# Graph attention and slice attention on one core: two long VectorE operations cut into pieces of 512 columns

## What was changed

The prefold of 2048 columns is issued as four operations of 512 columns, each with its own increment of `prefolded`, and TensorE waits for each quarter ahead of the matmul that reads it. The scaling of ten slots goes by five groups of two slots (512 columns) instead of two groups of five (1280 columns); the eleventh slot stays a group of its own. The waits that count groups follow `NG`. Two of the groups are scaled ahead of the last step of `pack` and of the scores, three behind.

```diff
-GROUPS = ((0, 5), (5, 10), (10, 11))
+GROUPS = ((0, 2), (2, 4), (4, 6), (6, 8), (8, 10), (10, 11))
...
-                                sp.wait_ge(prefolded, i + 1)
+                                sp.wait_ge(prefolded, 2 * PAIRS * (i + 1))
...
-                                    if n == 2 * (FOLDS - 2 * PAIRS):
-                                        pe.wait_ge(prefolded, tile + 1)
                                     h = j - (FOLDS - 2 * PAIRS)
+                                    pe.wait_ge(prefolded, 2 * PAIRS * tile + 2 * h + side + 1)
...
-                            v.scalar_tensor_tensor(half[:, u, :], adj[:, u, 0:PAIRS * FW], 2.0 ** (16 * (FOLDS - PAIRS)),
-                                                   adj[:, u, (FOLDS - PAIRS) * FW:N], ALU.mult, ALU.max).then_inc(prefolded, 1)
+                            for side in range(2 * PAIRS):
+                                at = slice(side * 512, (side + 1) * 512)
+                                v.scalar_tensor_tensor(half[:, u, at], adj[:, u, at], 2.0 ** (16 * (FOLDS - PAIRS)),
+                                                       adj[:, u, (FOLDS - PAIRS) * FW + side * 512:(FOLDS - PAIRS) * FW + (side + 1) * 512],
+                                                       ALU.mult, ALU.max).then_inc(prefolded, 1)
...
                             if softens:
                                 scale(i - 2, 0)
+                                scale(i - 2, 1)
                             if scans:
                                 pack(i, 6)
                                 score_edges(i)
                             if softens:
-                                scale(i - 2, 1)
+                                scale(i - 2, 2)
+                                scale(i - 2, 3)
+                                scale(i - 2, 4)
                                 soften(i - 2, 9)
                             if i >= 3:
                                 add(i - 3)
                             if softens:
                                 soften(i - 2, 10)
-                                scale(i - 2, 2)
+                                scale(i - 2, 5)
```

## What the kernel has to compute

```python
# layer 0: x is 8192 x 256, adj 8192 x 8192 with about 9 nonzeros a row
h = (x @ W.T).reshape(n, H, D)                       # x is layer-normalised; H = 8, D = 32
s_src = jnp.einsum('nhd,hd->nh', h, a_src)
s_dst = jnp.einsum('nhd,hd->nh', h, a_dst)
attn = s_src[:, None, :] + s_dst[None, :, :] + adj_matrix[:, :, None] * We[:, 0] + be
attn = jnp.where((adj_matrix > 0)[:, :, None], attn, -jnp.inf)
attn = jax.nn.softmax(jax.nn.leaky_relu(attn, 0.2), axis=1)
x = x + jnp.einsum('ijh,jhd->ihd', attn, h).reshape(n, H * D) + x_normalised @ Wr.T + br
# then a second layer (slice attention with a small state-space model), which the change doesn't touch
```

## Where the time went without the edit

| | before |
|---|---|
| median of 3 runs | 2019.77 us (2016.3 to 2027.53) |
| the profiled execution | 2023.66 us, its span 2021.9 us |
| busy over the span | PE 83%, DVE 77%, ACT 61%, POOL 56% |
| prefold (L729), 128x2048, x64 | 146.1 us busy, 2283 ns each |
| scaling (L530), 128x1280, x128 | 190.3 us busy, 1488 ns each |
| indirect gather (L694), x640 | 793.9 us busy, 1240 ns each |
| matmuls of the fold from `adj` and from `half` (L596), x1024 and x512 | 486.9 us and 234.4 us busy |

### Profiler output for the unedited kernel

One profiled execution on the slowest core, in us unless ns is written; L12 is line 12 of the kernel. 1 busy time (PEld: TensorE's weight loads), 2 busy tenths in 40 slices (PEclk: granted clock), 3 DMA queues, 4 the chain that ended last, 5 costly groups with the idle time before them and its releaser, 6 DMA issues. The chain is left out here.

```text
span 2021.9 us, 25527 instructions
## 1 busy us (share of the span) xinstructions
PE 1688.0 (83%) x5952; PEld 1032.8 (51%) x5952; DVE 1563.6 (77%) x4603; ACT 1234.2 (61%) x1655; POOL 1139.1 (56%) x992
## 2 busy tenths in 40 slices
PE   6996899999999999999999998402238989985798
PEld 5783455555555555555555555302224444444677
DVE  4663899999999999999999999377636777754222
ACT  1336888888888888888888885000007888871000
POOL 1332788888888887778888887327502222220530
PEclk9998999999999999999999999656668999996799
DMA  4676888889888888888898885143133222110376
GB/s 117 194 256 233 338 334 342 340 339 341 342 340 341 341 340 340 342 341 342 341 344 340 341 341 175 31 174 112 33 108 118 81 76 98 57 64 20 93 201 184
DMA packets 136362, 466.76 MB, mean 231 GB/s; under 512 B 26142, under 2 KB 87675, under 8 KB 127735
## 3 DMA queue, kind: packets, MB, share of 16 engines
q1 hardware_dynamic: 88818, 360.36, 47.3%
q0 software_dynamic: 38224, 96.85, 14.5%
q10 hardware_dynamic: 9216, 8.39, 1.2%
HBM read 435.74 MB, written 51.25 MB: 241 GB/s over the span
## 5 line engine op out<-in xcount | busy, mean ns | idle before, releaser
L694 POOL DMA_INDIRECT near<-node_table,column x640 | 793.9, 1240 | 214.2 <-issue 195.3
L596 PE MATMUL p_f<-adj,fold_diag 128*128 128x512 f32 x1024 | 486.9, 611 | 17.5 <-DMA payload<-in_lane_up 15.6
L660 ACT ACTIVATE seen<-adj 128x8192 bf16<-128x8192 f32 x64 | 450.0, 7031 | 49.0 <-DMA adj<-in_adj 39.5
L665 ACT ACTIVATE seen<-adj 128x8192 bf16<-128x8192 f32 x64 | 448.9, 7015 | 0.1
L609 PE MATMUL p_o<-near,ident 128*128 128x256 f32 x1280 | 298.4, 389 | 0.0
L596 PEld LDWEIGHTS p_f<-adj,fold_diag 128*128 128x128 f32 x1024 | 186.3, 193 | 207.8 <-issue 178.6
L609 PEld LDWEIGHTS p_o<-near,ident 128*128 128x128 f32 x1280 | 243.8, 195 | 31.6
L596 PE MATMUL p_f<-half,fold_diag 128*128 128x512 f32 x512 | 234.4, 601 | 0.0
L1468 POOL TENSOR_TENSOR slice_sum<-slice_sum,sw 128x512 f32<-128x512 f32 x63 | 82.1, 1303 | 211.8 <-DVE sw L1346 204.4
L530 DVE TENSOR_TENSOR near<-near,w 128x1280 f32<-128x1280 f32 x128 | 190.3, 1488 | 0.1
L1386 ACT ACTIVATE ex<-logit,top 128x64 f32<-128x64 f32 x512 | 170.7, 337 | 1.2 <-issue 1.0
(11 more groups left out here) (295 smaller groups left out, 2764.7 us busy)
## 6 DMA issues: line engine op xcount, KB each, us to landing
adj<-in_adj SPq DMA_DIRECT2D x64, 4096.0 KB, 14.6
slice_weights_t<-sw_t SPq DMA_DIRECT2D x64, 256.0 KB, 2.0
wt<-slice_weights_t SPq DMA_DIRECT2D x64, 256.0 KB, 2.9
near<-node_table,column POOLq DMA_INDIRECT x640
node_table<-row_out SPq DMA_DIRECT2D x64, 132.0 KB, 3.3
residual_rows<-x_sb SPq DMA_DIRECT2D x8, 1056.0 KB, 5.4
resid<-residual_rows SPq DMA_DIRECT2D x64, 132.0 KB, 2.8
x_sb<-in_x SPq DMA_DIRECT2D x8, 1024.0 KB, 7.7
```

What stands on the lines that cost most here:

```text
L596: mm = pe.matmul(p_f[u][:, at], fold_diag[:, g * P:(g + 1) * P], src, start=j == 0, stop=j == FOLDS - PAIRS - 1)
L660: nc.scalar.activation(seen[:], adj[:, u, :], ACT.Sign, accum_out=count[:, tile:tile + 1]).then_inc(counted, 1)
L665: nc.scalar.activation(seen[:], adj[:, u, :], ACT.Abs, accum_out=total[:, tile:tile + 1]).then_inc(counted, 1)
L694: pool.indirect_dma_start(out=near[:, n * SLOTS + k, :], out_offset=None, in_=node_table, in_offset=bass.IndirectOffsetOnAxis(ap=by, axis= ...
```

## Forecast, written ahead of the run

VectorE was taken to bound the loop: six added instructions a turn at 0.07 us make 0.42 us, 27 us over 64 turns, with nothing gained from freed time. Predicted 2047 us, between 2034 and 2060, with chance 0.86 for slower.

## On the chip

New time over old: 1.0073, so slower.

The changed kernel takes 2034.59 us (2027.72 to 2038.01, 13 runs) against 2018.93 us for the kernel before, a ratio of 1.0073 with a 95% interval of 1.0059 to 1.0087: about 15 us slower, where 27 us had been forecast. The lines of after that answer to those shown of before follow.

A forecast was written before the change was run, and what follows sets the result against it.

The forecast's parts named there:

- What bounds the loop: Loop over 64 row tiles: VectorE sets the pace, its instructions without a gap, a turn taking 16.84 us.
- The price of an added instruction: Prefold and scaling on VectorE: about 0.07 us fixed for each of six added instructions, 0.42 us a turn.
- the freed time: GpSimd's gathers start earlier, freeing one to two microseconds a turn, which become GpSimd waits and don't shorten VectorE's list.
- the 99.1%: VectorE's busy share in the loop over 64 row tiles before the change, taken as sign that it sets the pace.
- The strongest way to the other side: GpSimd's gathers hold the turn, VectorE only looks full: 0.4 us a turn net gain, about 1994 us; chance of faster 0.05.

## Looking back

### Why the prediction was right in direction and 1.7 times too large

**What bounds the loop: right.** The forecast said that VectorE sets the pace of the loop over 64 tiles. It is 99% busy before and after, the turn grew from 16.81 to 17.07 us with VectorE's own list, and neither two gathers fewer nor one gather more changed the turn otherwise than through an operation of VectorE that a gather held.

**The price of an added instruction: right.** The forecast worked out 0.07 us for each, 0.42 us for the six of a turn, from the spacing of a long and a short operation in the timeline before. The four operations of the prefold take 2.409 us where the one took 2.202, the five of the scaling 3.017 where the two took 2.811: 0.069 us for each, 0.413 us a turn, 25 us over the 60 steady turns.

**The step that failed: the forecast put at nothing what the freed time does to VectorE. It said that the time freed on GpSimd doesn't shorten VectorE's own list, and turns into waits of GpSimd.** It does turn into waits (2.37 us a turn), but that had a second effect. Before the change GpSimd gathered without a pause, and one gather lay beside VectorE's shift of the 16 codes of each row; that shift was held until the gather ended in 50 of the 60 steady turns, 0.42 us instead of 0.17. After the change the gathers finish 0.76 us ahead of the shift. That gives back 0.15 us a turn, 9 us over the loop, against the 25 us that the added instructions cost. This, a difference of two terms of which the forecast had only the larger, is the main cause of the measured 15 us. With nothing changed but two gathers of GpSimd left out, the kernel before took 2008.4 us instead of 2021.19, and its turn fell from 16.81 to 16.66 us. One gather added to the changed kernel left the turn at 17.07 us in most turns, as the shift began 0.47 us into the last gather. With the shift also moved 0.13 us back in VectorE's list, the turn was 17.33 us; moved back without the further gather, 17.13.

The forecast said that VectorE's instructions follow one another without a gap, and reckoned as if none of them could become shorter. The held shift counts as busy time, so the 99.1% contained it. A sign of it stands in the timeline before: the same kind of operation on the same 16 elements took 0.42 us at one place and 0.17 us 0.45 us later.

**The strongest way to the other side** (a faster kernel, about 1994 us) was priced on the supposition that the gathers hold the turn. They don't: with nine gathers in place of eleven the gain was the 0.15 us of the held shift, not the 2.6 us of two gathers. But the thought behind it, that VectorE looks fuller than it is because of GpSimd, was nearer to the truth than the sum was; it needed the place where one engine holds the other.

**The two halves are unlike, though each adds three instructions.** With the prefold alone split the kernel took 2034.1 us and a turn 17.01 us (+0.20), since the shift was still held in most turns; with the scaling alone split 2026.89 us and 16.91 us (+0.09), since the shift escaped in all steady turns, and the masking of the codes behind it, which a gather can hold too, in most. The kernel before took 2021.19 us in the same series. Where the last gather falls against the shift decides up to 9 us. The two halves sum to 0.30 us a turn, against 0.26 us for both together; in the totals, 13 and 6 us against 15, that difference isn't clear of the noise.

**Smaller terms, at the ends of the loop.** The second and third turns take 33.9 instead of 31.2 us. There VectorE waits for TensorE's fold (4.36 us in place of 2.87 in one of them), and TensorE works at a lower clock: its mean granted clock over the two turns is 0.85 instead of 0.95, and its busy time for the same 61 matmul records grows from 24.10 to 26.84 us, by as much as the two turns. From 216 to 219 us the granted clock is 0.50 after the change, the lower of the two levels (1.2 GHz), and 1.00 before it. From 210 to 214 us, ahead of that fall, TensorE was busy 0.64 us, and 1.02 us before the change. With two gathers left out of the kernel before it is 0.95 again and the turns take 31.2 us; with the prefold alone split 0.85 and 33.9 us, with the scaling alone split 0.80 and 34.9 us. So the lower clock makes these turns longer; why it stays low for longer where operations are split wasn't tried, and each kernel has one profiled execution. The drain behind the last scan is 3.4 us shorter. The last gather ends 24.3 instead of 26.9 us behind that scan, and the mean granted clock there is 0.83 instead of 0.76; the shares of the two weren't separated. Neither end of the loop was in the forecast, and they nearly cancel.

### What to carry to other kernels

On an engine that is busy all the time, splitting an operation costs the fixed part of each new instruction, here 0.069 us, and serving other engines sooner earns nothing by itself. Ahead of summing, compare the duration of each short operation with others of its kind and size: one that is longer and ends together with another engine's instruction may be a wait that the profile counts as work. If so, the timing of that other engine is a term of the sum too, and a part of the change can't be priced by its own instructions alone.

### What the runs showed of the hardware

A VectorE operation with a constant operand on 16 codes in SBUF (`TENSOR_SCALAR`: the shift, and the mask behind it) is held by a running indirect gather of GpSimd until that gather ends, if it starts late in it. The shift, at 0.55 to 0.62 us into a gather of 1.00 us, took 0.35 to 0.42 us instead of 0.17; at 0.46 to 0.49 us it took 0.17. The held ones end 0.01 to 0.03 us ahead of the gather's end. At 0.55 us for the shift, and at 0.56 us for the mask, both occur. A copy of one element from PSUM wasn't held: with the scaling alone split it took its 0.15 us at 0.62 to 0.64 us into the gather, in the turns where the mask ahead of it was free. The Trainium skill, on the page "SBUF — State Buffer", section "Who interferes with whom", says that `tensor_scalar` can enter the modes that take the pair of ports that VectorE shares with GpSimd, when its operands meet the conditions for them, and that whoever issues first has the pair for the whole instruction while the other is fully blocked. By that rule the traces agree in that the operation waits to the gather's end; they differ in that an operation which begins in the first 0.49 us of the gather isn't blocked, and there the measurement decides. That the ports are what it waits for is the page's reading; the runs show only the coincidence of the ends and its dependence on the gather.

The other way about, a gather that starts while VectorE runs an operation with two operands in SBUF waits for that one instruction, and ends 0.87 us behind it: it takes 2.36 us beside the prefold of 2048 columns, 1.88 and 1.19 us beside the scaling of 1280, and 1.06 and 1.51 us beside the prefold's quarters. So the wait ends at a boundary between two instructions even if the next follows at once. Beside a search for the largest values (`MAX8`, 1.22 us), which reads one operand, the gather stays at 1.00 us. The same section of the Trainium skill says that an operation with two SBUF inputs contends with a GpSimd instruction that reads SBUF; the long gather, which reads its index column there, beside the long prefold agrees with it.
